# Softmax weights turned by TensorE, the rank comparison moved within a period, and fewer phi on GpSimd

**Profiler page.** One profiled execution on the slowest core, in us unless ns is written; L12 is line 12 of the kernel. 1 busy time (PEld: TensorE's weight loads), 2 busy tenths in 40 slices (PEclk: granted clock), 3 DMA queues, 4 the chain that ended last, 5 costly groups with the idle time before them and its releaser, 6 DMA issues.

```text
span 1309.8 us, 22556 instructions; the slowest of 8 cores (1294.1 to 1309.8 us)
## 1 busy us (share of the span) xinstructions
PE 1036.1 (79%) x6618; PEld 507.0 (39%) x6724; DVE 729.2 (56%) x1640; ACT 576.1 (44%) x1199; POOL 356.5 (27%) x597
## 2 busy tenths in 40 slices
PE   2798779798878788887799876658666869999994
PEld 1343444344434344443344333334233434444441
DVE  3444677677677677675567655574254551044353
ACT  2564454546454546453355232246256444333111
POOL 3000134635353446355346311211010002013000
PEclk9799788889888889887788788769787989999997
DMA  9942446444435364424344950657962235855011
GB/s 232 171 95 59 104 101 117 89 106 102 94 85 109 65 123 96 89 50 89 89 90 93 153 110 17 115 132 136 102 140 49 51 71 96 141 86 151 17 65 48
DMA packets 135208, 128.63 MB, mean 98 GB/s; under 512 B 106118, under 2 KB 106630, under 8 KB 134320
## 3 DMA queue, kind: packets, MB, share of 16 engines
q1 hardware_dynamic: 116688, 76.60, 28.5%
q0 software_dynamic: 17824, 50.33, 20.6%
q10 hardware_dynamic: 576, 0.24, 0.1%
HBM read 114.56 MB, written 20.97 MB: 103 GB/s over the span
## 4 chain that ended last, share of the span: by engine, by line
PE 61%; DVE 14%; issue 9%; DMA 6%; ACT 5%; POOL 2%; SPq 1%; DVEq 1%; ACTq 0%; POOLq 0%
PE pj L1492 18%; PE pOO L1582 11%; PE pj L1550 11%; PE pj L1500 6%; DMA arena<-arena 3%; PE pj L1803 2%; DVE arena L876 2%; PE pj L1534 2%; PE pXY L1567 2%; PE pOO L1803 1%; PE pXY L1803 1%; DVE arena L814 1%; SPq L481 1%; DMA arena<-out,arena 1%; DVE arena L849 1%
## 5 line engine op out<-in xcount | busy, mean ns | idle before, releaser
L1492 PE MATMUL pj<-arena 128*128 128x512 bf16 x1242 | 297.1, 395 | 8.0 <-issue 5.2
L1492 PEld LDWEIGHTS pj<-arena 128*128 128x128 bf16 x1280 | 125.3, 101 | 158.2 <-issue 42.1
L1582 PE MATMUL pOO<-arena 128*128 128x512 bf16 x482 | 152.0, 467 | 18.6 <-DVE arena L834 14.0
L1500 PE MATMUL pj<-arena 128*128 128x512 bf16 x630 | 161.4, 405 | 2.8 <-ACT arena L1244 1.4
L1550 PE MATMUL pj<-arena 128*128 128x512 bf16 (+1 forms) x687 | 158.4, 386 | 6.5 <-ACT arena L1263 2.1
L534 POOL TENSOR_TENSOR arena<-arena 128x1 f32<-128x1 f32 x32 | 6.1, 191 | 394.8 <-DVE arena L797 394.8
L1550 PEld LDWEIGHTS pj<-arena 128*128 128x128 bf16 (+1 forms) x704 | 68.0, 99 | 90.2 <-issue 14.7
L774 DVE TENSOR_TENSOR arena<-pXY,arena 128x512 bf16<-128x512 f32 x128 | 82.0, 682 | 28.1 <-PE pXY L1567 27.6
L1500 PEld LDWEIGHTS pj<-arena 128*128 128x128 bf16 x640 | 63.7, 103 | 78.8 <-issue 26.6
L1209 ACT ACTIVATE arena<-arena 128x1024 bf16<-128x1024 f32 (+1 forms) x40 | 49.6, 1239 | 96.2 <-DVE arena L745 96.2
L1221 ACT ACTIVATE arena<-pj 128x512 f32<-128x512 f32 x128 | 75.9, 593 | 35.8 <-PE pj L1492 25.9
(11 more groups left out here) (195 smaller groups left out, 1649.0 us busy)
## 6 DMA issues: line engine op xcount, KB each, us to landing
arena<-x_in SPq DMA_DIRECT2D x64, 512.0 KB, 5.3
out<-arena SPq DMA_DIRECT2D x32, 512.0 KB, 2.9
arena<-w POOLq DMA_DIRECT2D x23, 256.0 KB, 5.1
arena<-w POOLq DMA_DIRECT2D x10, 512.0 KB, 18.8
arena<-w POOLq DMA_DIRECT2D x5, 1024.0 KB, 22.1
arena<-aqk POOLq DMA_DIRECT2D x16, 256.0 KB, 12.5
arena<-fqk POOLq DMA_DIRECT2D x16, 256.0 KB, 7.6
arena<-av POOLq DMA_DIRECT2D x2, 1024.0 KB, 28.8
```

The costliest lines, as they stand in the source:

```text
L1492: r = e.matmul(dst[:, 0:512], wa.c(key[2] * 1024 + k * 128, 128), xlnT.c(base + k * 512, 512), start=(k == 0), stop=(k == 7))
L1500: r = e.matmul(dst[:, 0:512], xlnT.c(base + k * 512 + (key[1] % 4) * 128, 128), wa.c(16384 + key[2] * 4096 + k * 512, 512), start=(k == 0) ...
L1582: r = e.matmul((pO5, pO6)[hf][:, 0:512], oT.c(k * 128, 128), wo.c(k * 1024 + hf * 512, 512), start=(k == 0), stop=(k == 7))
```

**Starting point.**

| what | before |
| --- | --- |
| time, median of 3 runs | 1309.22 us (1303.55 to 1343.42) |
| profiled execution: its own time, span of its slowest core | 1311.31 us, 1309.8 us |
| busy: TensorE, VectorE, ScalarE, GpSimd | 1036.1, 729.2, 576.1, 356.5 us |
| token periods, 124 to 818 us of the span: TensorE, VectorE, GpSimd busy | 563.1, 471.1, 285.9 us of 694 |
| unit steps, 868 to 1098 us: TensorE, VectorE, ScalarE busy | 166.3, 108.2, 114.8 us of 230 |
| feed-forward, 1098 to 1215 us: TensorE busy | 114.1 us of 117 |

**Computes.**

```python
# linear attention, phi(x) = elu(x) + 1, on layernorm(x)
q, k, v = (_phi(qkv[0]), _phi(qkv[1]), qkv[2])
...
    S = S + k_t[..., :, None] * v_t[..., None, :]
    z = z + k_t
    num = jnp.einsum('bhde,bhd->bhe', S, q_t)
    den = jnp.maximum(jnp.sum(z * q_t, axis=-1, keepdims=True), EPS)
...
# selected tokens
scores = x @ w_router
_, idx = jax.lax.top_k(scores, CAP)
x_sel = jnp.take_along_axis(x, idx[:, :, None], axis=1)
h = rmsnorm(x_sel, g1)
...
att = jnp.where(mask, -jnp.inf, att)
att = jax.nn.softmax(att, axis=-1)
o = jnp.einsum('bhqk,bkhd->bqhd', att, v).reshape(Bq, CAP, Dq)
x_attn = o @ W_out.T
h2 = rmsnorm(x_sel + x_attn, g2)
x_ff = jax.nn.silu(h2 @ W1.T) * (h2 @ W2.T) @ W3.T
out = x.at[jnp.arange(Bq)[:, None], idx].set(x_sel + x_attn + x_ff)
```

**Modification.** Three parts. The turn of the weights by DMA goes; instead a group `("p", u)` in step u + 2 turns them by TensorE into one of the two projection banks, and VectorE copies them to the same tile as before, after the row maximum of step u + 2. `rank_tile(n - 2)` stands behind the first mask of period n instead of behind the phi. GpSimd makes one phi in four of blocks 2 and up instead of one in two, VectorE the others; the waits for the last phi of a block follow. The picks of the second sequence stand before the groups of step 3 instead of behind them.

```diff
 
-    r = []
+
+    r = [("p", u - 2)] if u >= 2 else []
     if u < 4:
...
 def tail_groups():
-    r = [("op", 1, 2, 0), ("op", 1, 2, 1), ("o", 1, 3), ("u", 0, 16), ("op", 1, 3, 0),
+    r = [("p", 62), ("p", 63)]
+    r += [("op", 1, 2, 0), ("op", 1, 2, 1), ("o", 1, 3), ("u", 0, 16), ("op", 1, 3, 0),
          ("op", 1, 3, 1), ("u", 0, 17), ("u", 0, 18), ("h", 1, 2), ("u", 0, 19),
...
 for _k in ORDER:
-    if _k[0] in ("op", "t"):
+    if _k[0] in ("op", "t", "p"):
         _cv += 1
...
 def phi_by_gpsimd(key):
-    return key[1] >= 2 and key[2] % 2 == 1
+    return key[1] >= 2 and key[2] % 4 == 1
 
...
             sem("s_fden"), sem("s_fon"))
-        s_pT = [sem(f"s_pT{i}") for i in range(LAG)]
         s_lg, s_rs, s_bs, s_y = sem("s_lg"), sem("s_rs"), sem("s_bs"), sem("s_y")
...
                 blk = n // 4
-                wait_phi(e, ("qk", blk, 6))
+                wait_phi(e, ("qk", blk, 5))
                 wait_phi(e, ("qk", blk, 7))
...
 
-            def turn_p(u):
-                b, qt, pair = unit(u)
-                e.wait_ge(s_exp, u + 1)
-                if u < LAG:
-                    e.wait_ge(s_op, 64)
-                    e.wait_ge(s_x1, 32)
-                else:
-                    e.wait_ge(s_pv, u - LAG + 1)
-                e.dma_start_transpose(
-                    pt[b][u % LAG].ap(0, (128, 2 * (qt + 1)), (1, 128)),
-                    pb[b][u % LAG].c(0, 256 * (qt + 1))).then_inc(s_pT[u % LAG], 16)
-
-            for u in range(NU):
-                turn_p(u)
-                if u < 2:
-                    store_row(30 + u)
-                if u == 2:
-                    e.wait_ge(s_sc, 32)
-                    e.dma_start(out=g2bc.c(0, 1024), in_=g2_in[:, :]).then_inc(s_fc, 16)
+            for m in (30, 31):
+                store_row(m)
+            e.wait_ge(s_sc, 32)
+            e.dma_start(out=g2bc.c(0, 1024), in_=g2_in[:, :]).then_inc(s_fc, 16)
             for i in range(3):
...
                                     ).then_inc(s_wv[hf], 16)
-                    wait_phi(e, ("qk", 7, 14))
+                    wait_phi(e, ("qk", 7, 15))
                     e.memset(v1s[0].ap(64, (65, 64), (1, 1)), 1.0).then_inc(s_vones, 1)
...
                     x_shift(n + 8)
+                if n >= 2:
+                    rank_tile(n - 2)
                 if n >= 1:
...
                     phi(key)
-                if n >= 2:
-                    rank_tile(n - 2)
                 if 19 <= n < 23:
...
 
+            def keep_weights(u):
+                b, qt, pair = unit(u)
+                key = ("p", u)
+                e.wait_ge(s_g, GI[key] + 1)
+                w = 256 * (qt + 1)
+                e.tensor_copy(pt[b][u % LAG].c(0, w),
+                              pj[BANK[GI[key]]].bitcast(BF16)[:, 0:w]).then_inc(s_evv, 1)
+
             def weigh(k):
...
                 row_max(u)
+                if u >= 2:
+                    keep_weights(u - 2)
                 if u == 0:
...
                         make_h2(1, qt)
+            keep_weights(62)
+            keep_weights(63)
             weigh(22)
...
                 if u >= LAG:
-                    e.wait_ge(s_pT[u % LAG], 16 * (u // LAG))
+                    e.wait_ge(s_g, GI[("p", u - LAG)] + 1)
                 else:
...
                 for key in step_groups(u):
-                    if key[0] not in ("op", "t"):
+                    if key[0] not in ("op", "t", "p"):
                         evict(key)
...
                     rms(1, key[2])
-                if key[0] != "op":
+                if key[0] not in ("op", "p"):
                     evict(key)
...
                                      is_transpose=True)
+                elif kind == "p":
+                    b, qt, pair = unit(key[1])
+                    e.wait_ge(s_exp, key[1] + 1)
+                    for k in range(2 * (qt + 1)):
+                        r = e.matmul(dst.bitcast(BF16)[:, k * 128:(k + 1) * 128],
+                                     pb[b][key[1] % LAG].c(k * 128, 128),
+                                     identb.c(0, 128), start=True, stop=True,
+                                     is_transpose=True)
                 elif kind == "o":
...
                 if r == 0:
-                    wait_phi(e, ("qk", blk, 14))
+                    wait_phi(e, ("qk", blk, 13))
                     wait_phi(e, ("qk", blk, 15))
...
                 dst, a = sum_bank[k % 2], (pair % 3) * 130
-                e.wait_ge(s_pT[u % LAG], 16 * (u // LAG + 1))
+                wait_evicted(e, ("p", u))
                 if u % 32 == 0:
...
                     rank_sums(30, pj[2], 16, True)
+                if u == 3:
+                    for c in range(16):
+                        pick(1, c, gm, pj[2], 48)
                 for key in step_groups(u):
...
                     rank_sums(31, pj[2], 32, False)
-                if u == 3:
-                    for c in range(16):
-                        pick(1, c, gm, pj[2], 48)
                 if u >= LAG:
                     weighted(u - LAG)
-            for u in range(NU - LAG, NU):
+            for u in range(NU - LAG, NU - 2):
                 weighted(u)
             for key in tail_groups():
                 group(key)
+                if key[0] == "p":
+                    weighted(key[1])
             e.wait_ge(s_w3, 16 * 7)
```

**After the run.** New time over old: 0.9474, so faster.

The change takes the kernel from 1308.81 us to 1236.76 us, medians of 4 runs each; the ratio is 0.9474 with a 95% interval from 0.9453 to 0.9495. The profiled execution took 1236.16 us, its slowest core 1234.6 us.

What follows compares the result with a forecast made beforehand. The prediction took TensorE's waits in the token periods and the DMA-turned softmax weights in the unit steps as the bounds the change acts on: 1309 - 48 - 30 = 1231 us, 8 times in 10 between 1195 and 1275 us.

Steps and rivals of the forecast that it cites:

- the two halves of the sum: Whole kernel: 48 us gained in the token periods and 30 us in the unit steps, taken from 1309 us.
- The wait that was removed: Token periods: TensorE waits 50.7 us for VectorE's rank comparison and, at block starts, 13.5 us for GpSimd's last phi.
- What comes back: Token periods: of the 64 us of waits, 16 us were expected back as new waits.
- the rest: Period head: statistics, second mask and residual pushed back a microsecond or so, mostly covered by three projections before the attend.
- the token sum: Token periods: 64 us of waits, 16 of them back as new waits, so 48 us gained.
- the turn's sum: Unit steps: 54 us of DMA turn minus 24 us of TensorE transposes, so 30 us gained.
- The stall of the DMA: Unit steps: a queue hold of 16.96 us and transfers of 23.10 and 14.37 us, 54 us together.
- The transposes: Unit steps: turning by TensorE needs 320 transposes, 24 us at 0.61 us for eight.
- The copies: Unit steps: VectorE's copies, 0.9 us a unit, 56 us over 64 units, fit into its idle time.
- its strongest objection: Copies delay row maxima and hold banks, longer head delays the attend: about 1335 us; slower by over 2% given 0.06.

**Why the prediction came true, and where its steps did not.**

The measured 1236.76 us lie 6 us from the 1231 us that were forecast, but the two halves of the sum were both wrong, in opposite directions. It gave 48 us to the token periods and 30 us to the turn of the softmax weights; measured were 73 us and a loss of about 5 us. That the total came so close is luck: 25 us too little and 35 us too much nearly cancel.

**The main cause** is the order on VectorE at a period's end together with GpSimd's share of the phi. With only the comparison moved and the phi split changed, and the weights still turned by DMA, the kernel took 1235.9 us: that is all of the gain of the whole change. The token periods shrink from 689.7 to 616.9 us by these two edits. Neither does it alone: moving the comparison brought 43 us, and the new split alone made the kernel slower, 1320.03 us, because VectorE's added phi stood ahead of the comparison for which TensorE was waiting (58.0 instead of 40.2 us of such waits).

**The wait that was removed** was read rightly: 50.7 us at the comparison and 13.5 us at GpSimd's last phi on the slowest core, 70 us in the medians of the cores. **What comes back** was sized too small: 16 us were forecast, but TensorE's idle time in the token periods fell by 40.5 us only, so about 29 us came back. The wait that the prediction named, of the attend for the residual that the longer head delays, rose by 9.9 us, from 13.2 to 23.1. It had the rest covered by other work; yet the scores wait 18.2 instead of 13.0 us for the first mask, and the output projection 5.8 us for ScalarE's copy of its input, where it did not wait before.

**What the token sum lacked** is the clock. After most of its waits of over 2 us (about 23 of 26 a core) TensorE restarted at the lower of its two levels: eight matmuls of the output projection took 2.99 us after a wait of 2.97 us, where eight take 1.90 us at 2.4 GHz. Of such waits 7 a core are left, and the mean granted clock of the token periods rose from 0.89 to 0.95. The same matmuls now keep TensorE busy for 534.3 instead of 566.8 us: these 32.5 us, which the prediction put at nothing, and the 40.5 us of idle time make up the 73. The prediction took away the idle time and not the slow time behind it. The Trainium skill, "TensorE: Matmul & The Clock Gate", section "HAM oscillation — how this bites in real kernels", describes this for waits for DMA: a wait ahead of each piece of work throws the clock back every time, so that the transition is paid once a piece and not once a kernel. The trace agrees, for waits for VectorE: 2.99 us for eight right after a wait against 1.90 us.

**What the turn's sum had wrong** were all three of its terms. The stall of the DMA was put at 54 us, the length of three pieces of the chain of waits. Measured against a kernel that turns nothing, the DMA's turn costs 22.4 us. A transfer on the chain is not idle time: in the 40.4 us from which 40 of the 54 were read, TensorE was busy for 25.2 us with other groups, as the stretch of the kernel before shows (us; busy time of TensorE, weight loads, VectorE, ScalarE, GpSimd; granted clock, DMA share, GB/s):

```profile
904.00:944.40 40.40, 25.16 (x123) 10.51 (x123) 11.28 (x16) 12.93 (x23) 1.06 (x2) 0.79 1.15 121
```

Most of the 22.4 us are in one place: the two steps from unit 24 to 26 take 23.8 us before, 23.1 us with both edits and the DMA's turn, and 9.1 us with nothing turned (medians of the cores). The DMA engines were full then (the DMA share of 1.15): 0.64 of it is the queue with the loads of weights and the gathers, 0.51 the queue that carries the turn in small packets. That these loads held up the turn is argued from the trace; it was not tried.

The transposes were put at 24 us on the path and cost 13.1 us of it. Their matmuls take about what was put (six in 0.51 us in the kernel after); but TensorE's busy time in the unit steps rose by 17.6 us only, at a mean granted clock of 0.88 instead of 0.85, and its idle time fell by 4.8 us (medians of the cores). The copies were held to be free, since VectorE is busy for less than half of that stage; they cost 14.4 us. By themselves they are short, as the kernel after shows:

```profile
L1033 DVE COPY arena<-pj x64: 280/480/692, 757.9 to 997.6; 128x256 bf16<-128x256 bf16 x16, 128x512 bf16<-128x512 bf16 x16, 128x768 bf16<-128x768 bf16 x16, 128x1024 bf16<-128x1024 bf16 x16
...
  PE pj L1556: 7.1, 6
  PE pj L1769: 2.0, 2
  PE pS L1769: 1.4, 1
  PE pj L1507: 1.1, 3
```

About 31 us for all 64, where 56 were estimated; but they stand behind the row maximum in VectorE's order, and TensorE waits for them (the last lines above: who waited, us, times), to free one of the two projection banks and to have the weights: some 13.5 us over all such lines. That this is close to the measured 14.4 us is in part chance: TensorE's idle time as a whole rose by 5.6 us, and the other 9 us are busy time, at a clock back at 0.85. This is the way in which the prediction saw its strongest objection, banks held by copies ahead of the next maximum. It was right in kind, and it ate the gain of the turn; it was not large enough to make the kernel slower, since the token periods gave 73 us. So 22.4 us saved and 27.5 us spent: 5 us lost. The picks of the second sequence, which the whole change moves too, were not tried by themselves; their share of these 5 us is open.

**What to carry to other kernels.**

A repeated wait of the matmul engine is worth more than its length: add what the matmuls behind it lose at the lower clock, by the rows of the same instruction right after a wait and well into a busy stretch. With the new split of the phi alone the idle time stayed as it was, and 9 us were lost all the same, while the waits at the comparison grew longer (3.7 us at most instead of 3.1). Two waits that end at the same point hide each other, so price them together: here one edit alone lost 9 us of the token periods and brought 30 once the other was made. And a transfer on the chain of waits is worth at most the time in which the engine that bounds the stage stands still beside it, while an idle engine's added work costs time wherever another engine waits in order behind it.

**What the runs showed of the hardware.**

- The granted clock fell behind most waits of over 2 us within dense work (about 23 of 26 a core before): of 689.7 us of token periods TensorE was busy for 119.2 us at the lower level, and still for 50.7 of 616.7 us in the kernel after.
- VectorE copied bf16 out of PSUM quickly: 0.55 us for 768 columns, where statistics over 512 columns of fp32 took 0.70 us. The price by columns taken from fp32 was nearly twice too high.
- With TensorE's turn the unit steps took 275.0 to 275.3 us on all 8 cores; with the DMA's turn 267 to 280 us before the change. Only the slowest core counts, so some of the 5 us comes back at the end: the whole change and the kernel with its two other parts and the DMA's turn end within some 2 us of each other.
